# Attention, mixtures and two layers on eight cores: the attention's rounds become single calls in one order, a wait for the logits moves two units on, and half the forget products change engine

## The chip, the cores and the metric

The kernel runs on the eight cores of one Trainium2 chip. Each core takes 16 of the 128 batches and works alone. The metric is the device time in microseconds of the slowest core.

## The reference

x has 128 batches of 32 tokens with 128 features, cond has 64 numbers per batch. Four blocks follow each other, each added to x:

```python
x = x + L0_attn(L0_cond(x, cond))      # adapter of rank 32, layer norm, 16 heads of 64 with rope, softmax over 32 tokens
x = x + L0_ffn(L0_cond2(x, cond))      # modulated linear map, 8 experts (top 2 by softmax) and a shared one, silu gates, hidden 256
x = x + L1_attn(L1_cond(x, cond))      # attention among the 16 heads of a token; then a recurrence over the 32 tokens:
                                       #   h_kk = f h_kk + b k k^T, h_kv = f h_kv + b k v^T, o = solve(h_kk + diag(lamb), q) h_kv
x = x + L1_ffn(L1_cond2(x, cond))      # generated weights, rms norm, 8 experts (top 2), output added to its input
```

f = sigmoid(x Wf + delta) is the forget factor of a head at a token, b = sigmoid(x Wbet). The reference solves the 8x8 systems with 30 steps of conjugate gradients, the kernel with an elimination.

## The kernel before

A core has 512 tokens: four tiles of 128 (4 batches each) in the first attention, and two chunks of 256 in all that follows. All arithmetic is float32. Every engine has its own list of instructions, runs it strictly in order, and waits on semaphores that the other engines raise. What is late in a list therefore stops all behind it.

**The attention** (`attention_phase`) is written as a pipeline of turns t = -2 to 4 (`run`, `pipeline`). A turn does the adapter and norm of half t+2 (A), queries, keys and values of tile t+1 (Bq), scores and softmax of tile t (Cs) and the output of tile t-1 (Do); each engine has one `turn` function with its own order of these. In a turn VectorE does rope on the queries (a cosine product of 1024, two sine products of 512, an add of 640 elements, L489 to L505), the maximum and subtract of the scores (L561, L564), rope on the keys, the sum and reciprocal (L604, L607), four transposes of the probabilities (L544) and the residual x1 (L613). GpSimd adds the other 384 columns of rope (L452, L466), normalizes the probabilities (L474) and adds the output bias to x (L471), which is read tile by tile behind all weights on the SyncE queue. ScalarE copies PSUM to SBUF (queries L419, keys L425, values L430, outputs L416) and does the exponential (L408). TensorE's projections are at L240, transposes of queries and keys at L323 and L345, scores at L281, probabilities times values at L315, output projection at L336.

**The rest** (`mixing_phase`) hangs pieces into the turns through `mixing(t, place)`, which calls `beside`: gates of the modulations at (1, "start") on TensorE (L1022), `styles` at (0, "sum") and `demodulations`, `softplus_in` at (1, "start") on VectorE (L1986, L1993 to L1974, L2002), the first experts' units from turn 4. Behind the last turn comes `then()`, a list of single calls in a hand or planned order. An expert is two units of 128 hidden columns; a unit is `unit_up` (two products of 128x256, L971, L972, into one of three banks in rotation), `unit_silu` on ScalarE, `unit_mul` on VectorE (L1953), `unit_down` on TensorE (L992); `expert_scale` (ScalarE) weighs an expert's output and `expert_add` (GpSimd, L1894) adds it, or `unit_sum` on TensorE (L1001). Units 0 to 35 are the first layer's (18 per chunk), 36 to 67 the second's. Between them lie the head attention (`k_...`) and the recurrence (`m_...`) of both chunks, and the generated map (`s_...`). `m_own_forgets(c, n)` (L2166) builds, for half n of chunk c, the forgets times a mask, 16 heads of 32 steps; `m_forgets` multiplies them on TensorE (L1150) and `m_span` scans the result (L2231). `unit_up(36)` waits for `s_dve raw`, VectorE's copy of the logits out of PSUM (L2386), whose bank unit 38 will write.

Of the kernel before, what the change touches and what calls it, by code (L numbers as in the profile page):

```python
# [23 lines left out]
P = 128  # L24
# [16 lines left out]

NORMAL_TURNS = -2, 0
# [47 lines left out]
def attention_phase(nc, ctx, dram, ps, x1, arena, load_rest):  # L90
# [22 lines left out]
    x_in = arena([P, 2, D])  # L113
    xb = arena([P, 2, D])
# [42 lines left out]
    loaded_w = sem("loaded_w")  # L157
    LOADS, LOADS_W = 16, 3 * 16
# [7 lines left out]
    x_read = [sem("x_read_even"), sem("x_read_odd")]  # L166
    e_pool = Steps(sem("bias_pool"), "xb")
    a_pool = Steps(sem("adapter_pool"), "veps0 rstd0 veps1 rstd1")
    q_pe = Steps(sem("q_pe"), "q")
    b_pe = Steps(sem("qk_pe"), "k qT kT")  # L170
    b_dve = Steps(sem("rope_dve"), "qc qs1 qs2 qa kc ks1 ks2 ka")
    b_pool = Steps(sem("rope_pool"), "q k")
    b_act = Steps(sem("qk_act"), "qT k0 k1")
    c_pe = Steps(sem("scores_pe"), "v scores")
    c_act = Steps(sem("scores_act"), "v exp")
    c_dve = Steps(sem("softmax_dve"), "max sub sum rsum")
    c_pool = Steps(sem("softmax_pool"), "probs")
    d_dve = Steps(sem("out_dve"), "probsT x1")
    d_pe = Steps(sem("out_pe"), "pv y")
    d_act = Steps(sem("out_act"), "oT")  # L180

# [5 lines left out]
    psS, psA = ps[:, 6, :], ps[:, 7, :]  # L187

# [6 lines left out]

    def pipeline(stages):


        def turn(t, u, k):
            stages(t, u, k, 0 <= t + 2 < HALVES, *(0 <= t + d < TILES for d in (1, 0, -1)))  # L200

        return turn

    def run(turn):
        for t in range(-2, TILES + 1):
            turn(t, t % 2, t // 2)

    def sync(sp):
# [6 lines left out]
        for dst, name in ((w_qkv, "w_qkv"), (tables, "tables"), (w_out, "w_out")):  # L215
            load(dst, dram[name], loaded_w)
        load_rest(sp)

        def turn(t, u, k, A, Bq, Cs, Do):
            if 0 <= t + 2 < TILES:  # L220

                wait_if(sp, e_pool, "xb", t)
                sp.dma_start(x_in[:, u, :], dram["x"][bass.ds((t + 2) * P, P), :]).then_inc(x_read[u], 16)
        run(pipeline(turn))

    def tensor(pe, mixing):


        pe.wait_ge(loaded, LOADS)
        nc.tensor.matmul(psX[0:2 * AH, 0:B], w_dgb[:], condT[:], start=True, stop=True).then_inc(s_pe("dg"), 1)  # L230

        def up_gates():
            for i in range(2):
                last = nc.tensor.matmul(psY[:, i * B:(i + 1) * B], w_ugb[:, i, :], condT[:], start=True, stop=True)
            last.then_inc(s_pe("ug"), 1)

        def projected(bank, tile, part):

# [5 lines left out]
        def queries(tile):  # L244
            if not 0 <= tile < TILES:
                return
# [3 lines left out]

            if tile == 0:

                pe.wait_ge(*s_act.done("ugb"))
            pe.wait_ge(*a_act.done(f"xnT{tile % 2}", tile // 2))
            wait_if(pe, b_act, "qT", tile - 1)
            projected(psX, tile, 0).then_inc(q_pe("q"), 1)

        def values(tile):
            if tile == 0:

                pe.wait_ge(*a_act.done("xnT1"))

            wait_if(pe, c_act, "v", tile - 1)
            wait_if(pe, d_act, "oT", tile - 2)
            projected(psZ, tile, 2).then_inc(c_pe("v"), 1)

        def normalized(ta, i):

            pe.wait_ge(*a_dve.done(f"xn{tile_or_last(ta, i)}", ta))
            nc.tensor.transpose(adapter_bank(ta, i)[:, AT + i * P:AT + (i + 1) * P], xn[:, i, :], ident).then_inc(a_pe(f"xnT{i}"), 1)  # L270
# [2615 lines left out]
```

## Time and profile before

| | |
|---|---|
| median of 3 runs | 309.08 us (309.07 to 309.73) |
| profiled execution, own time | 307.79 us |
| its span on the slowest core, core 7 | 306.2 us |
| spans of the eight cores | 302.0 to 306.2 us |
| busy on core 7: TensorE, VectorE, ScalarE, GpSimd | 243.2, 194.1, 120.8, 48.2 us |
| granted TensorE clock, mean of core 7 | 0.897 of full |
| chain that ended last, by engine | PE 56%, DVE 19%, issue 12%, ACT 7% |

In the profile PE is TensorE's matmuls, DVE VectorE, ACT ScalarE, POOL GpSimd. A granted clock of 1.00 is 2.4 GHz, of 0.50 is 1.2 GHz; a value between is a stretch with both. The busy shares over the whole span say little here, as the kernel has stages with different limits; the stretches below are the ones to read. All rows are of core 7.

### The profile page before, as it was taken

To read this page: it belongs to the slowest core of one execution; us is meant where nothing else is said; L and a number is where in the kernel's file an instruction comes from. 1 tells how busy PE (TensorE), PEld (TensorE's weight loads), DVE (VectorE), ACT (ScalarE), POOL (GpSimd) and SP (SyncE) were. 2 spreads that over 40 slices of the span, in tenths; PEclk is the share of its full clock that TensorE was granted. 3 is DMA by queue.
4 is the path that set the end of the run, shared out by engine and by line. 5 is a ranking of instruction groups with operands and counts; after the bars stand their busy time and mean duration, and the time that the engine had idled before them with its cause. 6 is when DMAs were issued, how large, how long until landed. Compare 5 with 4: busy or idle time off the path is not lost.

```text
span 306.2 us, 7520 instructions; the slowest of 8 cores (302.0 to 306.2 us)
## 1 busy us (share of the span) xinstructions
PE 243.2 (79%) x2635; PEld 191.2 (62%) x2635; DVE 194.1 (63%) x475; ACT 120.8 (39%) x283; POOL 48.2 (16%) x64
## 2 busy tenths in 40 slices
PE   4689868379989999898979710497894899999994
PEld 2524534365768989687966610475484577778894
DVE  0238752879766444598845999988778776532431
ACT  2011442034553754759345350003432254434743
POOL 7104231052400031321002000000001000000113
PEclk9999998679999999999997765597599599999998
DMA  6999940000000000130000000000000000000001
GB/s 150 309 348 305 317 139 2 0 0 12 4 0 2 0 2 0 19 50 0 2 2 4 2 2 0 1 2 2 3 4 0 2 2 2 2 0 3 0 3 34
DMA packets 7825, 13.28 MB, mean 43 GB/s; under 512 B 4087, under 2 KB 6685, under 8 KB 7021
## 3 DMA queue, kind: packets, MB, share of 16 engines
q1 hardware_dynamic: 7789, 12.81, 14.0%
q8 instruction: 22, 0.36, 0.5%
q14 instruction: 14, 0.11, 0.1%
HBM read 12.29 MB, written 0.51 MB: 42 GB/s over the span
## 4 chain that ended last, share of the span: by engine, by line
PE 56%; DVE 19%; issue 12%; ACT 7%; POOL 2%; DMA 1%; DVEq 1%; ACTq 0%; POOLq 0%
PE ps L992 9%; PE ps L971 9%; PE ps L972 8%; PE ps L240 5%; PE ps L1094 2%; PE ps L336 2%; PE ps L1174 2%; PE ps L1117 2%; DVE shared L544 2%; DVE shared L2286 2%; DVE shared L489 2%; DVE shared L495 2%; ACT shared L1502 1%; DVE late L2300 1%; PE ps L1202 1%
## 5 line engine op out<-in xcount | busy, mean ns | idle before, releaser
L1953 DVE TENSOR_TENSOR p_hid<-p_sil,ps 128x256 f32<-128x256 f32 x68 | 27.4, 416 | 30.9 <-ACT p_sil L1502 21.8
L1502 ACT ACTIVATE p_sil<-ps 128x256 f32<-128x256 f32 x68 | 25.2, 384 | 31.7 <-PE ps L972 27.8
L1094 PE MATMUL ps<-w_ident,shared 128*128 128x128 f32 x128 | 16.7, 293 | 19.2 <-DVE shared L2142 19.0
L1094 PEld LDWEIGHTS ps<-w_ident,shared 128*128 128x128 f32 x128 | 16.0, 207 | 19.8 <-issue 19.8
L240 PE MATMUL ps<-shared 128*128 128x512 f32 x48 | 27.5, 708 | 0.9 <-ACT shared L393 0.7
L1502 ACT ACTIVATE p_scaled<-ps,p_cw 128x128 f32<-128x128 f32 x68 | 21.1, 364 | 11.5 <-PE ps L992 10.1
L971 PE MATMUL ps<-p_yT,w_w 128*128 128x256 f32 x72 | 22.8, 400 | 2.1 <-DVE p_hid L1953 1.3
L1502 ACT ACTIVATE shared<-ps 128x256 f32<-128x256 f32 (+4 forms) x26 | 9.2, 383 | 37.6 <-PE ps L1135 18.3
L972 PE MATMUL ps<-p_yT,w_w 128*128 128x256 f32 x72 | 22.3, 393 | 0.0
L971 PE MATMUL ps<-p_xnT,w_w_up 128*128 128x256 f32 x64 | 20.6, 406 | 0.1
L1502 ACT ACT_TABLE_LOAD x13 | 16.7, 1283 | 8.7 <-PE ps L972 7.1
L972 PE MATMUL ps<-p_xnT,w_w_up 128*128 128x256 f32 x64 | 20.0, 395 | 0.0
L992 PEld LDWEIGHTS ps<-w_w,p_hid 128*128 128x128 f32 x144 | 19.0, 191 | 1.4 <-issue 0.5
L1894 POOL TENSOR_TENSOR p_res<-p_res,p_scaled 128x256 f32<-128x256 f32 x16 | 12.0, 748 | 50.1 <-ACT p_scaled L1502 49.8
L992 PE MATMUL ps<-w_w,p_hid 128*128 128x128 f32 x144 | 19.6, 277 | 0.0
L992 PE MATMUL ps<-w_w_dn,p_hid 128*128 128x128 f32 x128 | 18.3, 280 | 0.5 <-ACT p_scaled L1502 0.5
L1906 POOL TENSOR_TENSOR p_rz<-p_ms,p_half 128x2 f32<-128x2 f32 x2 | 1.8, 918 | 106.6 <-DVE p_ms L2376 106.6
L992 PEld LDWEIGHTS ps<-w_w_dn,p_hid 128*128 128x128 f32 x128 | 16.7, 191 | 2.9 <-issue 2.3
L240 PEld LDWEIGHTS ps<-shared 128*128 128x128 f32 x48 | 9.6, 218 | 11.2 <-issue 11.0
L972 PEld LDWEIGHTS ps<-p_yT,w_w 128*128 128x128 f32 x72 | 14.3, 198 | 2.1
L971 PEld LDWEIGHTS ps<-p_yT,w_w 128*128 128x128 f32 x72 | 12.1, 194 | 4.7 <-issue 3.9
L315 PE MATMUL ps<-shared 128*64 128x128 f32 x128 | 9.5, 310 | 6.2 <-DVE shared L544 6.2
(250 smaller groups left out, 478.0 us busy)
## 6 DMA issues: line engine op xcount, KB each, us to landing
w_w<-w SPq DMA_DIRECT2D x1, 2304.0 KB
w_w_up<-w_up SPq DMA_DIRECT2D x1, 2048.0 KB
shared<-w_qkv SPq DMA_DIRECT2D x1, 1536.0 KB, 8.6
late<-early_rows SPq DMA_DIRECT2D x1, 1183.0 KB, 11.2
w_w<-w SPq DMA_DIRECT2D x1, 1152.0 KB
w_w_dn<-w_dn SPq DMA_DIRECT2D x1, 1024.0 KB
shared<-w_out SPq DMA_DIRECT2D x1, 512.0 KB, 10.4
w_own_heads<-own_heads SPq DMA_DIRECT2D x1, 256.0 KB
```

What stands on the lines that cost most here:

```text
L240: last = nc.tensor.matmul(bank[:, j * 512:(j + 1) * 512], xnT[:, tile, :], w_qkv[:, part * INNER + j * 512:part * INNER + (j + 1) * 512], ...
L315: last = nc.tensor.matmul(psZ[h % 2 * HD:(h % 2 + 1) * HD, h // 2 * P:(h // 2 + 1) * P], v[:, (u + 1) % 2, h * HD:(h + 1) * HD], pbd[:, h, ...
L336: last = nc.tensor.matmul(psS[:, 0:P], oT[:, p, :], w_out[:, p, :], start=(p == 0), stop=(p == PAIRS - 1))
L489: nc.vector.tensor_tensor(rc[:, i, :].rearrange("p (h f) -> p h f", f=HD), psum.rearrange("p (h f) -> p h f", f=HD), cos[:].unsqueeze(1).b ...
L495: nc.vector.tensor_tensor(rs[:, i, :].rearrange("p (h f) -> p h f", f=HD)[:, :, out], psum.rearrange("p (h f) -> p h f", f=HD)[:, :, other ...
L971: nc.tensor.matmul(bank[:, 0:CH], wa, x_in, start=True, stop=True)
L972: nc.tensor.matmul(bank[:, CH:2 * CH], wb, x_in, start=True, stop=True).then_inc(up, 1)
L992: last = nc.tensor.matmul(ps[:, bank, n * P:(n + 1) * P], tile_(hid[:, u % RING, :], n), weights, start=(which == 0 and n == 0), stop=(whi ...
L1094: last = nc.tensor.matmul(tile_(M_BANK[c][0], n), weighted[:, at:at + D], ident[:], start=(o == 0), stop=(o == H1 - 1))
L1502: return nc.scalar.activation(out_, in_, func, **kw)
L1894: tt(total, before, scaled[:, at % 2, :], ALU.add).then_inc(acc, 1)
L1953: tt(hid[:, u % RING, :], sil[:, u % RING, :], UP_BANK[u % RING][:, CH:2 * CH], ALU.mult).then_inc(mul, 1)
```

## The change

The turns of the attention are gone. Each piece is a function of its own (`a_keys`, `a_rope`, `a_probsT`, `a_y` and so on), with its waits, and each engine has one list of single calls from the first to the last instruction, in which the attention's pieces, the modulations and the units stand mixed. No product of the attention is added or removed. What differs:

- keys are projected, roped and transposed ahead of queries; the values of tile t+1 must be out of their bank before `a_pv(t)`;
- `styles()` stands behind tile 1's first rope product, `demodulations()` behind tile 1's subtract, `softplus_in()` and `softplus()` among the first units;
- the attention's last pieces (tile 3's softmax and its outputs, `a_y(2)`) stand among units 0 to 9 of the first layer;
- x is read with one DMA of 256 KB ahead of the early weights, into four tiles in which GpSimd adds the bias in place;
- the order of the calls in all later parts is new too, such as `m_gate_rank(1)` ahead of `s_early(0)` and `m_gate(1)` behind `unit_sum(19)`.

Two waits or operations change. In `unit_up` the wait for the logits' copy goes from unit 36 to unit 38. And the second half of the forgets is 16 activations on ScalarE in place of one product on VectorE. The core of the diff, on TensorE:

```diff
@@ tensor: unit_up
                 pe.wait_ge(*s_act[c].done("znT"))
-                if c == 0:
-                    pe.wait_ge(*s_dve[0].done("raw"))
+            elif u == FIRST[CHUNKS] + 2:
+                pe.wait_ge(*s_dve[0].done("raw"))
@@ tensor: m_forgets
-            pe.wait_ge(*g_dve[c].done(f"fm{n}"))
+            pe.wait_ge(*(g_act if n else g_dve)[c].done(f"fm{n}"))
@@ scalar
+        def m_own_forgets(c):
+            act.wait_ge(*g_dve[c].done("fb"))
+            if c:
+                act.wait_ge(*m_pe[c - 1].done("fa1"))
+            for h in range(H1):
+                last = copy(fm[:, 1, h, :], own_later[:], scale=fb[c][:, 0, H1 + h:H1 + h + 1])
+            last.then_inc(g_act[c]("fm1"), 1)
@@ sync
         for dst, name in ((w_qkv, "w_qkv"), (tables, "tables"), (w_out, "w_out")):
             load(dst, dram[name], loaded_w)
+        load(xb, dram["x"].rearrange("(t p) d -> p t d", p=P), x_read)
         load_rest(sp)
@@ tensor, the waits of two of the new functions
+        def a_pv(t):
+            pe.wait_ge(*d_dve.done("probsT", t))
+            pe.wait_ge(*v_act.done("v", min(t + 1, TILES - 1)))
+            wait_if(pe, d_act, "oT", t - 1)
...
+        def a_y(t):
+            pe.wait_ge(*d_act.done("oT", t))
+            pe.wait_ge(*c_dve.done("sub", min(t + 1, TILES - 1)))
+            wait_if(pe, y_dve, "x1", t - 1)
...
```

TensorE's new list up to unit 9, and VectorE's up to unit 3:

```
TensorE: a_dg a_ug a_down(0) a_fold(0) a_up(0) a_sum(0) a_turn(0,0) a_turn(0,1) a_keys(0) a_down(1) a_queries(0)
 a_fold(1) a_up(1) a_qkT(0,1) a_values(0) a_sum(1) a_keys(1) a_qkT(0,0) a_turn(1,0) a_turn(1,1) a_scores(0)
 a_queries(1) a_qkT(1,1) gates sums a_keys(2) a_values(1) a_qkT(1,0) a_scores(1) a_pv(0) a_queries(2) a_qkT(2,1)
 a_values(2) a_y(0) a_keys(3) a_qkT(2,0) a_pv(1) a_scores(2) a_queries(3) a_y(1) key_demodulation a_qkT(3,1)
 key_demodulation_rows a_qkT(3,0) f_x1T(0) a_values(3) f_y(0) a_scores(3) a_pv(2) unit_up(0) unit_up(1) f_r0(0)
 unit_up(2) a_y(2) unit_up(3) unit_down(0) unit_down(1) unit_up(4) unit_up(5) a_pv(3) unit_down(2) unit_down(3)
 unit_down(4) unit_up(6) unit_down(5) unit_up(7) unit_up(8) unit_up(9) a_y(3) ...
VectorE, from tile 1 on (r: rope of tile, 1 keys or 0 queries): r(1,1) c, a_norm(1,1), squared_weights, r(1,1) s1 s2 a,
 a_max(0) a_sub(0), r(1,0) c, styles, r(1,0) s1 s2 a, a_total(0) a_over(0), r(2,1) c s1 s2, a_probsT(0), r(2,1) a,
 a_max(1) a_sub(1), demodulations, a_total(1), r(2,0) c, a_over(1), r(2,0) s1 s2 a, a_probsT(1) a_x1(0), r(3,1) c s1 s2 a,
 a_max(2) a_sub(2), r(3,0) c s1 s2 a, a_total(2) a_x1(1) a_over(2) f_xm(0) a_probsT(2) f_yT(0) a_max(3) a_sub(3)
 a_total(3) a_over(3) f_logits(0) unit_mul(0) unit_mul(1) a_probsT(3) unit_mul(2) f_weights(0) softplus_in unit_mul(3) ...
```

On ScalarE the second half's forgets stand behind unit 35's silu, ahead of `m_value(0)` and `expert_scale(16)`, `expert_scale(17)`; for chunk 1 behind `m_queries(0)`, ahead of `m_value(1)` and `m_key_rows(1)`.

## Rows read from the trace of the kernel before

**Rows 1.** The page: VectorE, granted clock and DMA rate in 40 slices of 7.65 us

```profile
DVE  0238752879766444598845999988778776532431
...
PEclk9999998679999999999997765597599599999998
...
GB/s 150 309 348 305 317 139 2 0 0 12 4 0 2 0 2 0 19 50 0 2 2 4 2 2 0 1 2 2 3 4 0 2 2 2 2 0 3 0 3 34
```

**Rows 2.** Busy of PE, PEld, DVE, ACT, POOL by stretch; then PEclk, DMA share, GB/s

```profile
20.09:92.95 72.86, 57.63 (x552) 38.76 (x551) 52.20 (x95) 24.08 (x29) 19.76 (x20) 0.91 0.30 94
93.51:167.14 73.63, 69.17 (x630) 60.77 (x630) 44.07 (x107) 42.65 (x105) 12.16 (x16) 0.98 0.05 8
167.14:242.29 75.15, 45.36 (x976) 35.39 (x975) 65.85 (x169) 20.46 (x58) 2.58 (x3) 0.73 0.01 2
242.29:302.36 60.07, 58.51 (x449) 49.17 (x448) 28.46 (x97) 30.25 (x83) 5.23 (x8) 0.97 0.01 4
```

**Rows 3.** Waits of VectorE from 16 to 93.6: us in total, times, longest

```profile
DVE p_style L1986 <- PE ps L1022: 6.4, 1, 6.4
```

**Rows 4.** VectorE in time order, attention: start us, us, line, operation, tiles, [idle before]

```profile
34.93 1.31 DVE L505 TENSOR_TENSOR shared<-shared 128x640 f32<-128x640 f32 x1 [0.58 <-DVE shared L495]
...
49.16 0.52 DVE L1986 TENSOR_SCALAR p_style<-ps,w_vecs 128x16 f32<-128x16 f32 x3 [6.42 <-PE ps L1022]
...
73.44 1.28 DVE L495 TENSOR_TENSOR shared<-ps,shared 128x512 f32<-128x512 f32 x2
74.90 0.83 DVE L505 TENSOR_TENSOR shared<-shared 128x640 f32<-128x640 f32 x1 [0.17 <-DVE shared L495]
75.64 0.68 DVE L561 TENSOR_REDUCE p_mx<-ps 128x16 f32<-128x512 f32 x1
...
77.10 1.21 DVE L489 TENSOR_TENSOR shared<-ps,shared 128x1024 f32<-128x1024 f32 x1
```

**Rows 5.** The same view, three more stretches

```profile
42.00:62.00 20.00, 11.92 (x122) 8.41 (x124) 10.55 (x27) 3.23 (x4) 3.85 (x4) 0.75 0.02 5
130.00:150.00 20.00, 18.57 (x123) 16.74 (x122) 17.68 (x29) 14.15 (x34) 4.01 (x5) 1.00 0.14 21
270.00:290.00 20.00, 19.63 (x128) 16.84 (x128) 6.56 (x23) 11.74 (x31) 1.70 (x3) 1.00 0.00 1
```

**Rows 6.** TensorE in time order, attention and first units

```profile
58.80 3.45 PE L315 MATMUL ps<-shared 128*64 128x128 f32 x30 [6.23 <-DVE shared L544]
...
79.65 2.02 PE L336 MATMUL ps<-shared 128*128 128x128 f32 x16 [0.41 <-ACT shared L416]
...
94.02 0.59 PE L972 MATMUL ps<-p_yT,w_w 128*128 128x256 f32 x2
94.45 0.59 PE L971 MATMUL ps<-p_yT,w_w 128*128 128x256 f32 x2
```

**Rows 7.** Groups of ScalarE by form, and VectorE's second product of the forgets

```profile
L1502 ACT ACTIVATE p_sil<-ps 128x256 f32<-128x256 f32 x68 | 25.2, 384 | 31.7 <-PE ps L972 27.8 <-DVE p_hid L1953 3.7
...
L1502 ACT ACTIVATE p_ex<-p_s 128x16 f32<-128x16 f32 x4 | 0.9, 216 | 0.0
...
166.56 0.69 DVE L2171 TENSOR_TENSOR shared<-shared,w_own_later 128x512 f32<-128x512 f32 x1
```

**Rows 8.** TensorE, then VectorE, in time order, around unit 36

```profile
239.53 1.02 PE L1135 MATMUL ps<-shared,w_g 128*8 128x256 f32 x2
...
242.29 1.22 PE L971 MATMUL ps<-p_xnT,w_w_up 128*128 128x256 f32 x2
243.30 1.06 PE L972 MATMUL ps<-p_xnT,w_w_up 128*128 128x256 f32 x2
244.16 1.06 PE L971 MATMUL ps<-p_xnT,w_w_up 128*128 128x256 f32 x2
...
240.08 0.16 DVE L2386 COPY p_p<-ps 128x16 f32<-128x16 f32 x1
...
246.35 0.42 DVE L1953 TENSOR_TENSOR p_hid<-p_sil,ps 128x256 f32<-128x256 f32 x1 [2.41 <-ACT p_sil L1502]
```

More of the change, by code:

```diff
@@ L242, in projected, with a_queries @@
             return last
[L244 to L246 removed]
+        def a_queries(tile):
             if tile == 0:
@@ L947, in tensor @@
     def tensor(pe):
+        a_dg, a_ug, a_down, a_fold, a_up, a_sum, a_turn, a_queries, a_keys, a_values, a_qkT, a_scores, a_pv, a_y = attend["tensor"](pe)
         def unit_up(u):
@@ L1497, in tensor @@
-        return beside, then
+        a_dg()
+        a_ug()
+        a_down(0)
+        a_fold(0)
+        a_up(0)
+        a_sum(0)
+        a_turn(0, 0)
+        a_turn(0, 1)
+        a_keys(0)
+        a_down(1)
+        a_queries(0)
+        a_fold(1)
+        a_up(1)
+        a_qkT(0, 1)
+        a_values(0)
+        a_sum(1)
+        a_keys(1)
+        a_qkT(0, 0)
+        a_turn(1, 0)
+        a_turn(1, 1)
+        a_scores(0)
+        a_queries(1)
+        a_qkT(1, 1)
+        gates()
+        sums()
@@ new lines, in tensor @@
+        a_keys(2)
+        a_values(1)
+        a_qkT(1, 0)
+        a_scores(1)
+        a_pv(0)
+        a_queries(2)
+        a_qkT(2, 1)
+        a_values(2)
+        a_y(0)
+        a_keys(3)
+        a_qkT(2, 0)
+        a_pv(1)
+        a_scores(2)
+        a_queries(3)
+        a_y(1)
+        key_demodulation()
+        a_qkT(3, 1)
+        key_demodulation_rows()
+        a_qkT(3, 0)
+        f_x1T(0)
+        a_values(3)
+        f_y(0)
+        a_scores(3)
+        a_pv(2)
+        unit_up(0)
@@ new lines, in tensor @@
+        m_states(0, 0, 1)
+        m_states(0, 1, 0)
+        m_states(0, 1, 1)
+        m_keys(0)
+        m_gate_rank(0)
+        m_gate(0)
+        k_mix(1, 0, 0)
+        k_mix(1, 0, 1)
+        k_mix(1, 1, 0)
+        k_mix(1, 1, 1)
+        k_y(1)
+        m_forget_logits(1)
+        m_project_k(1)
+        m_project_v(1)
+        m_queries(0)
+        m_forgets(1, 0)
+        m_key_query(0)
+        m_outputs(0, 0)
+        m_outputs(0, 1)
+        m_forgets(1, 1)
+        m_states(1, 0, 0)
@@ new lines, in scalar @@
+        m_squares(0)
+        m_planes(0)
+        unit_silu(35)
+        m_own_forgets(0)
+        m_value(0)
+        expert_scale(16)
+        expert_scale(17)
+        m_key_rows(0)
+        k_x2T(1)
+        k_kxdup(1)
+        m_keep(0, 0, 0)
+        m_keep(0, 0, 1)
+        m_keep(0, 1, 0)
+        k_scores(1, 0)
+        m_keep(0, 1, 1)
+        m_keys(0)
+        m_gate_rank(0)
+        k_scores(1, 1)
+        k_exp(1, 0)
+        k_exp(1, 1)
+        k_y2T(1)
+        m_gate(0)
+        m_tanh(1)
```

2149 lines of the change are left out of this document (1056 added, 1093 removed).

## The prediction

> **What bounds the kernel now.** I read four views, in this order. First the page's slices, to see where VectorE is full and where TensorE's clock is low [rows 1]. Then the busy time of each engine in four stretches, cut at events of the kernel: VectorE's first rope product, the first expert unit, the last down product of the first layer, and unit 36, the second layer's first [rows 2]. The reader is to see a different limit in each. In the units (93.51 to 167.14 and 242.29 to 302.36) TensorE is busy 69.17 of 73.63 us and 58.51 of 60.07: those stretches move but hardly shrink. From 167.14 to 242.29 VectorE is busy 65.85 of 75.15. In the attention, 20.09 to 92.95, no engine is full: VectorE has 52.20 of 72.86, TensorE 57.63. There the engines wait for each other, and an order can win. Third, VectorE's waits there name the largest place: 6.4 us before the styles [rows 3]. Fourth, the instructions in time order show why [rows 4]. VectorE comes to `styles()` in turn 0, ahead of tile 0's softmax sum, but TensorE issues `gates()` only at the start of turn 1; so VectorE has nothing before 49.16. The demodulation chain and `softplus_in` then stand ahead of tile 0's transposes, and TensorE waits 6.23 us for these at `a_pv` of tile 0 (58.80) [rows 6], with the granted clock at 0.75 over 42 to 62 us [rows 5].
>
> **Part 1, the attention in one order.** Nothing is removed, so the sum is about waits. Needed before `yT` of chunk 0 is what VectorE did from 20.09 to 92.95, 52.20 us [rows 2], less what the new order puts behind `yT`: tile 3's maximum and subtract (1.46, from 75.64 to 77.10 in tile 2 [rows 4]) and its sum and reciprocal, at most as much. That leaves about 49.5 us. Dependent pairs add some 0.2 each (the sine products end at 74.72, the add that needs them starts at 74.90 [rows 4]); with about 15 such pairs, 3 us. 20.1 + 49.5 + 3 gives 72.6 as VectorE's floor for `yT`. TensorE's floor for the first unit: 57.63 us less `a_y(2)`, now behind unit 2 (2.02 [rows 6]), after 20.09, is 75.7. It includes time at the lower clock level that a denser order gives back.
> Then I walked through the new lists by hand with durations of such rows. `styles()` now stands behind tile 1's first rope product, with `gates()` done by 38.5 us, the demodulations behind tile 1's subtract, and keys come before queries, so each rope finds its projection ready. Where I still find VectorE waiting it is short: about 0.5 at the second rope of tile 0, 1 at the second adapter half's statistics. TensorE waits about 1 us for tile 0's transposes and 1 for GpSimd's share of the rope. `yT` comes at about 75, and the first unit, behind `a_scores(3)` and `a_pv(2)`, at 75.4. Adding 1.6, since GpSimd and VectorE run beside each other more often (one rope add took 1.31 beside it, another 0.83 [rows 4]), gives 77. Before it is 93.51 [rows 2]: **−16.5**. Ends: 72.6 (floor) gives −21; if half of VectorE's 20.7 us of idle time stays, 84 gives −9.5. I take 77, as the walk has both engines' orders in it.
> The load of x moves ahead of the weights as one transfer of 256 KB. The first slices of the page move 305 to 348 GB/s, and loads end in the sixth slice, before 46 us [rows 1]; at that rate it costs 0.8 us. What needs the loads behind it comes well after they land, so I take 0; without that cover, 0.8.
> **Part 2, the attention's tail among the units.** Behind the first unit TensorE had `a_pv(3)` and `a_y(3)`, now it has `a_y(2)` too: +2.0 in a stretch where it is 94% busy. Tile 3's maximum, subtract, sum and transposes go into VectorE's queue between the first products of units, and units 3 to 5 wait for these; VectorE is busy 44.07 of 73.63 there [rows 2], so this delay of a few us can be partly caught up. Two exponentials (`k_exp`) are now neighbours on ScalarE, which saves a pair of table loads, and `softplus`, now apart from the logits' exponential, costs a pair. Net for the part: **+1.5** (0 to +5).
> **Part 3, half the forgets on ScalarE.** VectorE loses two products of 512 elements, the one at 166.56 and its like, 0.69 each [rows 7]: −1.4 at most, where VectorE bounds. ScalarE gets 16 activations of 32 elements, twice. No such row exists. The nearest are 216 ns for 16 elements and 384 for 256 [rows 7], so 3.5 to 6.1 us each time, nearest to the first. Behind the first batch on ScalarE stand `m_value(0)`, scales 16 and 17, and through these GpSimd's last add, `k_x2T(1)` on TensorE and `k_xk(1)` on VectorE. But unit 35's silu is now ahead of the batch, so the batch lies beside `m_forgets` and three down products. I put the last scale between 1 us earlier and 3 us later than before, counted from the forget logits. Behind the second batch are `m_value(1)` and the key rows, for which `m_states(1)` waits; TensorE comes there about as late. Net **−0.5** (−1.4 to +4).
> **Part 4, the third unit waits for the logits.** TensorE's queue shows the gate's first product at 239.53 and unit 36 behind the gate at 242.29, while VectorE copied the logits at 240.08 [rows 8]. So unit 36 didn't wait for the logits: the gate stood before it. The moved wait alone is worth nothing; moving `m_gate(1)` behind unit sum 19 and `m_gate_rank(1)` ahead of `s_early(0)` lets unit 36 start at about 239.6. VectorE's 2.41 us idle before unit 36's product (246.35) go with it. The gate's work returns, at the higher level some 1 us. I take **−2.0** (−2.7 to 0). Late next is ScalarE's table load before the first silu, then TensorE itself.
>
> **The sum.** −16.5 + 1.5 − 0.5 − 2.0 = −17.5. The profiled execution has a span of 306.2 and an own time of 307.79, so 1.6 lie around it: 288.7 and 290.3. The median, 309.08, is 1.3 above the profiled execution's own time; from it, 291.6.
>
> **Rivals.**
> A, half the gain: the lists are fixed, and one late item stops all behind it. For it speaks that `a_pv(0)` stands ahead of `a_queries(2)` and waits for tile 0's transposes and tile 1's values, and that these transposes stand ahead of tile 2's rope add. If each of tiles 1 to 3 loses 2 to 4 us this way, `yT` comes near 84. Against it: VectorE has something to do nearly everywhere in the list. It gives 300, between 296 and 304.
> B, slower: the lower clock level. The units' pairs start 0.43 apart at 2.4 GHz (94.02, 94.45 [rows 6]) and 0.86 at 1.2 GHz (243.30, 244.16 [rows 8]). It decides from 17.5 us of the higher level's work on done at the lower: then the gain is gone. For it: the granted clock is 0.75 where TensorE has gaps, and new gaps would be in new places. Against: the dense stretches are at 1.00 (130 to 150, 270 to 290 [rows 5]), and the attention gets denser, not thinner. If 25 us were hit: 317.
> The Trainium skill, page "TensorE: Matmul & The Clock Gate", section "Wait — 56ns, not 53.3ns?", has a rule against every change that makes matmuls denser on eight cores: once three cores of a die run dense matmuls, the die drops to 13/16 of the clock. Rows 5 have 1.00 where TensorE is fullest, so the trace disagrees; by the rule the units would take 1.23 times as long, case B by another road.
> C, more than the forecast: VectorE's floor, the higher level throughout 42 to 62, and 2 us won in the recurrent stretch. It gives 285.
> D, the change doesn't do what it says for the logits: by rows 8 their wait wasn't the one that ended last. Should the gate then come back on the path, part 4 is 0 and the total 293.6; it lies within the forecast.
>
> **How the numbers follow.** Forecast (with D) 0.66, A 0.18, B 0.04, C 0.12. The forecast's own range is 287 to 296. For 8 in 10 I reach into C and most of A: 285 to 302. Faster by over 0.2% (about what a measurement of this kernel can tell from no change) is the forecast, C and nearly all of A: 0.95. Within 0.2%: 0.01. Slower: 0.04.
>
> **What would show each step.** Right: first unit at 75 to 79, no wait of VectorE above 2 us between its first rope product and `yT`, none of TensorE above 2 at the first `a_pv`, granted clock near 1 in 42 to 62; the first layer's units in 72 to 76 us; the 16 activations below 4 us and the last scale no later, counted from the forget logits; unit 36 straight behind the router product. Wrong: VectorE waiting for projections in tiles 2 and 3 (A), pairs of units 0.86 apart in the first layer (B), or VectorE idle for over 3 us before `k_xk(1)` with ScalarE in its batch (part 3). The forecast fails most likely in my hand walk, where each wait hangs on the one before.

## The result, and the profile after

The changed kernel takes 297.58 us (median of four runs, 297.30 to 297.72; a fifth took 297.02) against 309.4 for the kernel before on the same chips: ratio 0.9606, 95% interval 0.957 to 0.964. The forecast was 291.6: the gain is 11.8 us and not 17.5. In some executions the clock of a whole die is down and the time some per cent longer; these are left out of all ratios, and of the times of the kernels below. The profiled execution has an own time of 297.3 and a span of 295.8 on its slowest core, core 2, so 10.4 less than the span of before.

Page of the kernel after, VectorE, granted clock and DMA rate in 40 slices of 7.4 us (before: [rows 1]):

```profile
DVE  0238869897783247987559999877465884623321
...
PEclk9999979999999999999986757975755599999999
...
GB/s 134 312 338 316 230 298 8 1 3 3 2 0 2 0 1 37 33 2 0 4 2 4 0 0 1 4 0 3 4 2 1 0 1 2 2 2 2 18 2 18
```

Cuts at the same events as in [rows 2], on core 2, but for the first stretch, which runs on to the first unit (in [rows 2] it ends with `yT`, here at 77.0). Busy of PE, PEld, DVE, ACT, POOL; then granted clock, DMA share, GB/s:

```profile
20.71:78.02 57.31, 50.06 (x535) 33.20 (x534) 48.73 (x90) 22.00 (x26) 18.65 (x19) 0.97 0.41 120
78.02:150.48 72.46, 70.26 (x648) 60.99 (x647) 46.00 (x112) 45.10 (x118) 13.54 (x17) 1.00 0.05 8
150.48:231.04 80.56, 50.54 (x970) 38.12 (x971) 62.67 (x161) 24.58 (x78) 2.39 (x3) 0.67 0.01 2
231.04:291.50 60.46, 58.99 (x452) 49.78 (x453) 29.93 (x104) 30.90 (x85) 5.06 (x7) 0.96 0.01 4
```

The attention shrinks as meant: VectorE is busy 48.73 of 57.31 us there (52.20 of 72.86 before), at a granted clock of 0.97. The third stretch grows. It has as many TensorE instructions as before (970 and 976), but TensorE is busy 50.54 us with them where it was 45.36, at a granted clock of 0.67 where it was 0.73. In the second stretch the clock is 1.00 with TensorE busy for 97% of it on eight cores; the 13/16 of the Trainium skill (page "TensorE: Matmul & The Clock Gate", section "Seeing it yourself") doesn't show here either.

Measured by five events on the slowest core of each profile (core 7 before, core 2 after):

| stretch | before | after | change | forecast |
|---|---|---|---|---|
| start to first unit | 93.51 | 78.02 | -15.5 | -16.5 |
| to the end of the first layer's last down product | 73.6 | 72.4 | -1.3 | +1.5 |
| to chunk 1's x2 turned | 1.85 | 3.85 | +2.0 | } |
| to unit 36 (recurrent stretch) | 73.3 | 76.8 | +3.5 | } -2.5 |
| to the end | 63.9 | 64.8 | +0.9 | } |
| sum (spans) | 306.2 | 295.8 | -10.4 | -17.5 |

The view of the cores shows that core 2 alone doesn't tell it. Span and mean granted clock of after:

```profile
core 0: 290.7 us, clock 0.916
core 1: 294.5 us, clock 0.895
core 2: 295.8 us, clock 0.896
core 3: 294.5 us, clock 0.901
core 4: 291.8 us, clock 0.904
core 5: 290.0 us, clock 0.927
core 6: 294.2 us, clock 0.890
core 7: 289.8 us, clock 0.927
```

All eight have their first unit at 77.35 to 78.24 and x2 turned at 153.6 to 154.5. Then they part: cores 0, 4, 5 and 7 reach unit 36 after 71.1 to 72.4 us, cores 1, 2, 3 and 6 after 75.8 to 76.8. The metric is the slowest core, so it takes the second kind. Which cores are quick changes from one execution to the next: in the other four of this kernel none to two cores end below 292 us, not always the same ones. Where they part is seen in TensorE's queue. Core 2, from chunk 1's second forget product to the map (columns: start us, us, engine, line, operation, tiles, shapes, count, [idle before, releaser]):

```profile
204.39 2.08 PE L1057 MATMUL ps<-shared,w_same_batch 128*128 128x512 f32 x2
206.39 2.87 PE L1081 MATMUL ps<-shared,w_w 32*32 32x48 f32 x127
210.03 3.08 PE L1081 MATMUL ps<-shared,w_w 32*32 32x48 f32 x126 [0.77 <-issue]
213.82 0.37 PE L1081 MATMUL ps<-shared,w_w 32*32 32x48 f32 x3 [0.72 <-issue]
...
214.74 1.02 PE L1042 MATMUL ps<-shared,w_g 128*8 128x256 f32 x2
215.69 1.22 PE L1130 MATMUL ps<-p_x2T,w_ident 128*128 128x256 f32 x2
```

and the same on core 7:

```profile
205.10 6.03 PE L1081 MATMUL ps<-shared,w_w 32*32 32x48 f32 x253
211.58 0.33 PE L1081 MATMUL ps<-shared,w_w 32*32 32x48 f32 x3 [0.45 <-issue]
...
212.21 0.60 PE L1042 MATMUL ps<-shared,w_g 128*8 128x256 f32 x2
212.73 0.70 PE L1130 MATMUL ps<-p_x2T,w_ident 128*128 128x256 f32 x2
```

The 256 small products are `m_states` of chunk 1. On core 2 they come in three pieces, with gaps in which nothing that the profile shows is waited for ("issue"), and behind them the large products take 1.7 times what they take on core 7: TensorE has gone to its lower level, 1.2 GHz, and stays there through the whole map to unit 38. The small products take the same at either level, so they don't show when it fell; the granted clock does. Core 2, PE busy and then the granted clock:

```profile
207.98:211.40 3.42, 2.65 (x120) 1.00 0.02 5
211.40:213.10 1.70, 1.70 (x81) 0.50 0.00 0
```

So the fall lies inside the second piece, behind the first gap and ahead of the second. Core 7, without the first gap, keeps 1.00 until 220.3, 8.4 us behind the states. In the kernel before the same 256 lie in one or two pieces, and all eight cores are at 1.00 in the 6 us behind them. Here is core 7 of before:

```profile
221.99 5.99 PE L1174 MATMUL ps<-shared,w_w 32*32 32x48 f32 x256
227.91 0.70 PE L1223 MATMUL ps<-p_x2T,w_ident 128*128 128x256 f32 x2
```

The second loss, the handover from the last down product to x2 turned, is on all cores (3.6 to 4.2 us, 1.85 before). VectorE and ScalarE of core 2 at the end of the first layer:

```profile
155.00 0.42 DVE L2007 TENSOR_TENSOR shared<-ps,p_style 128x256 f32<-128x256 f32 x1 [2.72 <-PE ps L917]
```

```profile
146.74 3.49 ACT L1443 ACTIVATE shared<-w_own_later,shared 128x32 f32<-128x32 f32 x16
150.13 1.52 ACT L1443 ACTIVATE p_values<-ps 32x256 f32<-32x256 f32 x4
151.67 1.14 ACT L1443 ACTIVATE p_scaled<-ps,p_cw 128x128 f32<-128x128 f32 x4
```

The last line is scales 16 and 17; GpSimd's last add and x2 turned follow it. ScalarE's batch of forgets is as short as estimated, 3.49 us, but it stands in front of them, and the last down product had ended at 150.4.

### The profile page after: what moved, and what is told of

Its sections match the earlier page's. It is cut to its first block, busy times and chain, and to the rows that moved or that the text cites. A ratio compares the mean times of both kernels' runs of the same rounds, so it can differ in the third digit from the quotient of the medians.

```text
span 295.8 us, 7575 instructions; the slowest of 8 cores (289.8 to 295.8 us)
## 1 busy us (share of the span) xinstructions
PE 243.0 (82%) x2635; PEld 189.5 (64%) x2635; DVE 190.3 (64%) x473; ACT 126.3 (43%) x315; POOL 48.2 (16%) x64
## 4 chain that ended last, share of the span: by engine, by line
PE 57%; DVE 17%; issue 13%; ACT 6%; POOL 3%; DMA 1%; DVEq 1%; POOLq 0%; ACTq 0%
PE ps L876 9%; PE ps L897 8%; PE ps L877 8%; PE ps L263 6%; PE ps L320 3%; ACT shared L1443 3%; PE ps L1081 2%; PE ps L917 2%; DVE shared L2275 2%; DVE shared L511 1%; DVE late L2289 1%; PE ps L912 1%; PE ps L297 1%; PE ps L1109 1%; DVE shared L2131 1%
## 5 line engine op out<-in xcount | busy, mean ns | idle before, releaser
L1001 PE MATMUL ps<-w_ident,shared 128*128 128x128 f32 x128 | 17.3, 298 | 13.0 <-DVE shared L2131 13.0
L263 PE MATMUL ps<-shared 128*128 128x512 f32 x48 | 26.4, 681 | 0.0
L1001 PEld LDWEIGHTS ps<-w_ident,shared 128*128 128x128 f32 x128 | 16.5, 212 | 13.7 <-issue 13.7
L876 PE MATMUL ps<-p_yT,w_w 128*128 128x256 f32 x72 | 22.2, 390 | 0.2
L877 PE MATMUL ps<-p_yT,w_w 128*128 128x256 f32 x72 | 21.4, 379 | 0.0
L897 PE MATMUL ps<-w_w,p_hid 128*128 128x128 f32 x144 | 20.2, 278 | 0.7 <-issue 0.4
L897 PEld LDWEIGHTS ps<-w_w_dn,p_hid 128*128 128x128 f32 x128 | 16.8, 191 | 2.2 <-issue 1.4
L397 POOL TENSOR_TENSOR shared<-shared 128x384 f32<-128x384 f32 x8 | 12.2, 1524 | 27.5 <-DVE shared L436 27.1
L1443 ACT ACTIVATE shared<-ps 128x256 f32<-128x256 f32 (+4 forms) x26 | 8.9, 378 | 16.3 <-PE ps L917 5.9
L877 PEld LDWEIGHTS ps<-p_yT,w_w 128*128 128x128 f32 x72 | 13.7, 190 | 1.9
L877 PEld LDWEIGHTS ps<-p_xnT,w_w_up 128*128 128x128 f32 x64 | 12.9, 201 | 2.0
## 6 DMA issues: line engine op xcount, KB each, us to landing
shared<-x SPq DMA_DIRECT2D x1, 256.0 KB, 12.8
```

The lines of the kernel that those rows point to most:

```text
L263: last = nc.tensor.matmul(bank[:, j * 512:(j + 1) * 512], xnT[:, tile, :], w_qkv[:, part * INNER + j * 512:part * INNER + (j + 1) * 512], ...
L397: nc.gpsimd.tensor_tensor(rot[:, i, POOL_ROPE], rc[:, i, POOL_ROPE], rs[:, i, POOL_ROPE], ALU.add).then_inc(r_pool[i]("a"), 1)
L876: nc.tensor.matmul(bank[:, 0:CH], wa, x_in, start=True, stop=True)
L877: nc.tensor.matmul(bank[:, CH:2 * CH], wb, x_in, start=True, stop=True).then_inc(up, 1)
L897: last = nc.tensor.matmul(ps[:, bank, n * P:(n + 1) * P], tile_(hid[:, u % RING, :], n), weights, start=(which == 0 and n == 0), stop=(whi ...
L1001: last = nc.tensor.matmul(tile_(M_BANK[c][0], n), weighted[:, at:at + D], ident[:], start=(o == 0), stop=(o == H1 - 1))
```

## Experiments

Two theories of the missing 6 us. T: the batch on ScalarE costs 2 us of handover, and the lower level of TensorE behind the states costs some 5 us on the slowest cores. R: the new order of the later calls is to blame. All kernels are edits of after; times are medians, with the ratio to the kernel before on the same chip.

**1 and 2. Forgets back on VectorE**, both chunks, or chunk 0's alone:

```diff
@@ scalar
-        m_own_forgets(0)
-        m_own_forgets(1)      # stays in the second kernel
@@ vector
         m_key(0)
+        m_own_forgets(0, 1)
...
         m_norm_step(1, "w0")
+        m_own_forgets(1, 1)   # not in the second kernel
```

> Both second halves of the forgets are VectorE's product again, ahead of the first scan (chunk 0) and behind w0 of the key norm (chunk 1); all else as after. Theory: ScalarE's batch of 3.5 us stands in front of scales 16 and 17, so TensorE turns chunk 1's x2 3.9 us behind its last down product where before it took 1.8. With the batch gone this gap is 1.8 to 2.0 again, and the time is 295.5 (2.0 less), if the rest stays. Rival: VectorE bounds there, its 0.69 us product comes back on the path twice and eats most of that: 296.9. Rival two: the second batch delays the states of chunk 1 as well; then the recurrent stretch is 2 us shorter on all cores too: 293.5.

> Only chunk 0's second half of the forgets is back on VectorE; chunk 1's stays on ScalarE. Theory: the first batch is the one that costs (scales 16 and 17 and GpSimd's last add wait behind it), the second has cover; so this gives all of what both back give: 295.5, with 1.8 to 2.0 us from the last down product to x2 turned. Rival (the second batch costs as well): it stays 1 to 2 us above the kernel with both back.

Both back: 296.3 us (296.01 to 296.56), ratio 0.9602, interval 0.957 to 0.964. Chunk 0's alone: 296.09, ratio 0.9603. The ratios don't part these from after (0.9606), though each run of these lies below each run of after (297.02 to 297.72). The trace is sharper: x2 is turned 2.8 us behind the last down product on every core, where after has 3.6 to 4.2. So the first batch costs 1.1 us on core 2 (0.8 to 1.4 on the others), the second nothing, and the theory's 2 us were too much: TensorE now waits 1.83 us for VectorE's product. The recurrent stretch is 75.6 to 76.9 us on all eight cores: no core takes the quick way here.

**3. The logits' wait back on unit 36:**

```diff
             elif g == 0:
                 pe.wait_ge(*s_act[c].done("znT"))
-            elif u == FIRST[CHUNKS] + 2:
-                pe.wait_ge(*s_dve[0].done("raw"))
+                if c == 0:
+                    pe.wait_ge(*s_dve[0].done("raw"))
```

> The wait for the logits' copy is back on unit 36; the order of after is kept. In the profile of after, unit 36 starts at 231.04 and the copy lies at 231.67. Theory: straight behind the router product unit 36 would now wait for the copy, 0.8 to 1.2 us, part of it won back as VectorE's product of unit 36 stands late in its queue: 298.0 (0.4 more). Rival: the moved wait is the gain of the unit's early start, 2 us: 299.6. Rival two: nothing at all, 297.6, since VectorE comes to unit 36's product later than that anyway.

298.16 us, ratio 0.9666, interval 0.963 to 0.970. Unit 36 now waits for the copy, as TensorE's queue of core 2 shows:

```profile
232.11 1.19 PE L875 MATMUL ps<-p_xnT,w_w_up 128*128 128x256 f32 x2 [0.89 <-DVE p_p L2374]
```

With the gate out of the way the moved wait is worth 0.9 us at unit 36. What it is worth in the time isn't settled: the medians are 0.6 us apart, the intervals of the two ratios overlap, and in this kernel all eight cores have the long recurrent stretch (77.0 to 77.6 us) while the rest takes what it took in after (64.7 to 65.0). In the kernel before the gate stood ahead of the wait [rows 8]; that it was worth nothing there is read from these rows, and no run tried it.

**4. The later calls in the order of before.** From the first head attention's mixes on, TensorE, ScalarE and VectorE keep the order of before; both forgets are on VectorE, the logits' wait on unit 36. It moves about 100 calls; the end of the recurrent stretch on TensorE stands for them:

```diff
@@ tensor
         m_states(1, 1, 1)
-        m_keys(1)
-        m_gate_rank(1)
         s_early(0)
         s_ogT(0)
+        m_keys(1)
...
         s_r1(0)
+        m_gate_rank(1)
+        m_gate(1)
         unit_up(36)
```

> The attention and the first layer's units as after; from the last stage of the first head attention on, TensorE, ScalarE and VectorE have the order of before, with both forget halves on VectorE and the logits' wait on unit 36. Theory: all of the gain is the attention's, the later order lost some of it. First unit at 78.0, last down of the first layer at 150.4, x2 turned 1.8 later, the recurrent stretch 73 to 74.3 on all eight cores as before, 63.9 from unit 36 to the end: 78.0 + 72.4 + 1.8 + 73.8 + 63.9 + 1.6 = 291.5. Rival (the later order with the early gate and the moved wait does gain its 2 to 2.5 us, and the loss sits in the handover from the attention): 299.5 or more.

300.3 us, ratio 0.9733, interval 0.970 to 0.977: my theory's 291.5 fell, and so did the thought that the old order would bring the old recurrent stretch. It is 75.4 to 79.1 us long, though it took 73.0 to 74.2 with the same calls in the same order before. The last down product comes 74.5 to 75.7 us behind the first unit, 2.1 later than in after. Core 0 of this run:

```profile
207.79 2.87 PE L1080 MATMUL ps<-shared,w_w 32*32 32x48 f32 x127
211.25 3.07 PE L1080 MATMUL ps<-shared,w_w 32*32 32x48 f32 x126 [0.60 <-issue]
215.32 0.37 PE L1080 MATMUL ps<-shared,w_w 32*32 32x48 f32 x3 [1.00 <-issue]
215.66 1.19 PE L1129 MATMUL ps<-p_x2T,w_ident 128*128 128x256 f32 x2
```

The same pieces of 127, 126 and 3 as in after, and the same lower level behind them. R is refuted: the new order, with the gate and the logits' wait in it, wins 4.0 us over this kernel behind the same attention (run 1, 296.3), and the recurrent stretch loses its level in either order.

**5 to 7. Work for nobody.** On the kernel of run 1, products of constants into an idle bank:

```diff
@@ tensor, "busy before states"
+        for _ in range(2):
+            nc.tensor.matmul(ps[:, 3, :], same_batch[:], own_heads[:], start=True, stop=True)
         m_queries(0)
...
+        for _ in range(1):
+            nc.tensor.matmul(ps[:, 3, :], same_batch[:], own_heads[:], start=True, stop=True)
         m_outputs(0, 0)
@@ tensor, "busy before znT"
+        for _ in range(3):
+            nc.tensor.matmul(ps[:, 3, :], same_batch[:], own_heads[:], start=True, stop=True)
         s_znT(0)
```

> The kernel with both forget halves back on VectorE, and three products more on TensorE, whose results nobody reads (one-matrix by constants, 512 columns, into a bank that is idle there): two ahead of chunk 0's queries, where TensorE waits 2.48 us, and one ahead of its first output product, where it waits 0.71. They add work and remove nothing. Theory: the later part of the recurrent stretch is long because TensorE runs it at the lower of its two levels after a thin stretch (granted 0.50 from 190 to 205), so these products bring the higher level back for the states and the map: recurrent stretch 71 to 73 us where it is 76.5, time 292.5. Rival (the order of the calls is what costs): the products only add their own time, one of them 0.3 to 0.5 us on the path: 296.7.

> The kernel with both forget halves back on VectorE, and three such idle products on TensorE ahead of the transposes of the normed z, where it waits 3.38 us for ScalarE. Three take 3.1 us at the lower level, so they fit the wait. Theory: units 36 to 38 then start at the higher level (pairs 0.43 apart where they are 0.86), which gives back 2 us: 294.3. Rival (the level doesn't follow what TensorE did there, or follows too late): 296.3, no change, or 0.3 slower where the products reach beyond the wait.

> Both sets of idle products: two and one ahead of the states of chunk 1, three ahead of the transposes of the normed z. Theory: both effects add, 76.5 less 4 to 5 us in the recurrent stretch and 2 in the first units: 290.5. Rival (order, not clock): 297.0. At the higher level three products take 1.6 us of the 3.4 us wait, so the second set may hold the level less well than alone: then 292.5.

295.94, 296.9 and 296.07 us (ratios 0.9597, 0.9612, 0.9599): none wins anything, yet each tells something. With the products ahead of the states the granted clock is 0.92 to 1.00 from 8 to 4 us ahead of them (0.50 in run 1), and cores 3, 4 and 5 need 71.0, 70.0 and 69.0 us for the recurrent stretch and end at 286.7 to 289.3. The others fall to 0.50 behind the states as before, and they set the time. So TensorE's work ahead isn't all. Ahead of the transposes the price was wrong: one such product is two records, so three take 5.5 us at the lower level, in a wait of 3.4. And the level of the first units matters little. On core 0 of the kernel with both sets unit 36 starts at the higher level, and TensorE then waits for VectorE:

```profile
222.64 0.68 PE L876 MATMUL ps<-p_xnT,w_w_up 128*128 128x256 f32 x2
...
227.35 1.48 PE L897 MATMUL ps<-w_w_dn,p_hid 128*128 128x128 f32 x8 [1.88 <-DVE p_hid L1946]
```

From there to the end it takes 64.6 us, where core 5 of the first of the three, with unit 36 at the lower level, takes 64.7. Over the second and third kernel it is 64.1 to 64.6 us on the six cores with unit 36 at the higher level, and 64.6 to 64.7 on the ten others.

**8. Chunk 0's second forget product on TensorE two calls later,** on the kernel of run 1:

```diff
@@ tensor
-        m_forgets(0, 1)
         k_x2T(1)
         k_kx(1)
+        m_forgets(0, 1)
```

> The kernel with both forget halves back on VectorE; on TensorE the product of chunk 0's second half stands behind the key map of chunk 1 (two calls later). In the profile of the kernel with both halves back, TensorE waits 1.83 us there for VectorE's product, ahead of turning chunk 1's x2: 2.8 us from last down to x2 turned, where before it took 1.8. Theory: the gap becomes 1.6 to 1.9 us and the rest moves with it: 295.4. Rival: VectorE bounds from there on and reaches its key product no earlier: 296.3.

296.3 us, no change. x2 is turned 2.3 us behind the last down product and not 2.8; what TensorE waits for there is now GpSimd's add, 2.30 us.

**9 and 10. The place of the states in TensorE's list.** The gaps come at the same products on every core, and they moved from 127 to 121 with the three products of run 5, which are six records. So I took them for ends of blocks of instructions, and moved the ends:

```diff
@@ tensor, on the kernel of run 1 (60 in the other kernel)
+        pe.wait_ge(mul, END[CHUNKS - 1])
+        for _ in range(112):
+            nc.tensor.matmul(UP_BANK[1][0:N, 0:16], own_heads[0:N, 0:N], own_heads[0:N, 0:16], start=True, stop=True)
         k_mix(1, 0, 0)
```

> The kernel with both forget halves back on VectorE, and 112 tiny products (32 by 32 by 16, result read by nobody) on TensorE where it waits 11.4 us ahead of the second head attention's mixes, so they cost nothing. What they change is where in TensorE's list the states of chunk 1 stand. In the trace the 256 small products of these states come in pieces of 127, 126 and 3, with 1.4 to 1.9 us of gaps between them in which TensorE waits for nothing that the profile shows; in the kernel before, in pieces of 141 and 115, with 0 to 0.5 us. Theory: the instructions arrive in blocks of 126 such products, a gap comes where two blocks end inside the states, and after more than 0.7 us of gaps the granted clock falls to 0.50 for the map. 112 more products move the ends to 15 and 141, as before: gaps below 0.5, granted clock 1.00 for the 6 us behind the states on all cores, recurrent stretch 71 to 72 us, time 291.5. Rival: the pieces and the clock come from what TensorE did in the 10 us ahead of the states; then nothing changes, 296.3.

> The same with 60 tiny products, the control: about the same work in the same wait, but the ends of the blocks move to 67 and 193, both inside the states. Theory: two gaps there, 1.2 to 1.9 us, clock 0.50 behind them on most cores, 296.3. Rival (the added work in the wait is what helps, or nothing does): the same time as with 112.

With 112: 294.45 to 294.79 us (three of six executions count), ratio 0.9537, interval 0.947 to 0.961. The interval overlaps that of run 1, but each of the three lies below each of run 1 (296.01 to 296.56). Seven cores need 70.3 to 71.0 us for the recurrent stretch and end at 287.8 to 289.4; core 1 needs 75.2. With 60: 295.01 us, ratio 0.955, five cores at 71.6 to 72.0 and three at 74.9 to 75.5. Core 7 and core 1 with 112:

```profile
204.94 5.81 PE L1081 MATMUL ps<-shared,w_w 32*32 32x48 f32 x256 [0.23 <-issue]
```

```profile
205.38 3.51 PE L1081 MATMUL ps<-shared,w_w 32*32 32x48 f32 x158
209.41 2.33 PE L1081 MATMUL ps<-shared,w_w 32*32 32x48 f32 x98 [0.52 <-issue]
```

The pieces didn't come where I had put them (141, and 67 and 193), since each product makes two records: 127 less 224 plus two blocks of 127 or 128 is 158, and 127 less 120 plus one is 134, which is what the traces show (134 and 122 with 60). So 60 was no control with two gaps but a case between: one gap, of 0.56 to 1.20 us on seven cores. TensorE's clock in the 8 us ahead of the states is 0.50 to 0.59 with 112, and 0.50 to 0.56 in run 1, so it isn't that the added work had brought the level up before. Gaps within the states and the granted clock of the 6 us behind them, by core:

| kernel | gaps, us (0: none above 0.15) | clock behind |
|---|---|---|
| before | 0 to 0.49 | 1.00 on eight |
| after, cores 0, 4, 5, 7 | 0.45 to 0.72 | 1.00 |
| after, cores 1, 2, 3, 6 | 0.76 to 1.49 | 0.50 |
| run 1 | 1.37 to 1.91 | 0.50 on eight |
| run 4 | 0.67 on core 7; 1.04 to 1.73 | 0.72; 0.50 on seven |
| run 5, cores 3, 4, 5 | 1.27, 0.54, 0 | 1.00 |
| run 5, the others | 1.64 to 2.10 | 0.50 |
| run 9 (112) | 0 to 0.42; 0.52 on core 1 | 1.00 on seven; 0.51 |
| run 10 (60) | 0 to 1.20 | 0.50 on three, 0.82 to 0.88 on five |
| run 12 | 0 to 0.25 | 1.00 on eight |

Between kernels the level goes with the gaps. Within one it isn't ordered by their sum: in run 10 a core with 1.20 us is at 0.87 and one with 0.64 at 0.50, and the 0.7 us that I had named as the limit parts nothing (0.52 fell on core 1 of run 9, 1.27 didn't on core 3 of run 5). The place of the first gap parts them better. Over all 14 profiled kernels, with eight cores each, the level in the 6 us behind the states is: without a gap ahead of record 247, 18 cores are at 1.00 and one at 0.82; with the first gap at record 134 to 164, 13 of 21 are at 1.00, four at 0.83 to 0.88 and four at 0.50 or 0.51; with the first gap at record 121 or 127, 70 of 72 are at 0.50. Place and size of the gaps go together there, so which of them counts isn't shown.

The trace also holds what the gaps wait for. Its list of DMA transfers has a kind "instruction". Their number in after, and with 112 products more (packets, MB, share):

```profile
q8 instruction: 22, 0.36, 0.5%
```

```profile
q8 instruction: 24, 0.39, 0.5%
```

Each is of 16 KB. With 60 they are 23, so they go with the length of TensorE's list (240 and 448 records more, with the weight loads). In all 14 traces there are 170 gaps in these states, and every one ends 2.2 to 2.9 us behind the start of such a transfer and 1.2 to 1.6 us behind its end: on core 2 of after one runs from 207.29 to 208.56 and the products go on at 210.03, the next from 211.32 to 212.57, and they go on at 213.82. By this timing the gaps are waits for the list itself.

**11. Chunk 1's gate back ahead of unit 36,** on the kernel of run 1:

```diff
@@ tensor
         m_keys(1)
-        m_gate_rank(1)
...
         s_r1(0)
+        m_gate_rank(1)
+        m_gate(1)
         unit_up(36)
@@ scalar
         s_znT(0)
+        m_keys(1)
+        m_gate_rank(1)
+        m_gate(1)
         s_e1(0)
```

> The kernel with both forget halves back on VectorE, and chunk 1's gate where it was before: its rank product and the gate itself on TensorE behind the router product and ahead of unit 36, ScalarE's copies for them ahead of the logits' exponential. The logits' wait stays on unit 38. Theory: unit 36 then stands behind the gate, 2.8 us from rank product to unit 36 as in the profile of before, less 1.0 for the rank product that no longer stands ahead of the map: 298.1 (1.8 more). Rival: VectorE sets the pace of the first units there (with the clock at the higher level from unit 36 on, TensorE waited 1.88 us for VectorE's product), so the earlier unit is worth little: 296.6.

298.09 us, ratio 0.9654, interval 0.961 to 0.970: 1.8 us more than run 1, as the theory had it. The recurrent stretch is 76.8 to 78.5 us.

**12. Together:**

```diff
@@ tensor, on the kernel of run 1
-        m_forgets(0, 1)
         k_x2T(1)
         k_kx(1)
+        m_forgets(0, 1)
...
+        pe.wait_ge(mul, END[CHUNKS - 1])
+        for _ in range(106):
+            nc.tensor.matmul(UP_BANK[1][0:N, 0:16], own_heads[0:N, 0:N], own_heads[0:N, 0:16], start=True, stop=True)
         k_mix(1, 0, 0)
...
+        for _ in range(2):
+            nc.tensor.matmul(ps[:, 3, :], same_batch[:], own_heads[:], start=True, stop=True)
         m_queries(0)
...
+        for _ in range(1):
+            nc.tensor.matmul(ps[:, 3, :], same_batch[:], own_heads[:], start=True, stop=True)
         m_outputs(0, 0)
```

> What the runs so far point to, together: both forget halves on VectorE; chunk 0's second forget product on TensorE behind chunk 1's key map (0.5 us earlier x2 there); 106 tiny products in the 11.4 us wait and the two and one idle products ahead of the states, so that the ends of the instruction blocks lie at 37 and 164 of the states' 256 products. With 112 tiny products alone seven cores of eight had the higher level behind the states and ended at 288 to 289, and the eighth, with a gap of 0.52 us, at 293. Theory (gaps and what TensorE did before both count towards the level): all eight cores keep the higher level, recurrent stretch 69 to 71 us, time 77.9 + 72.4 + 2.3 + 70.5 + 64.8 + 1.6 = 289.5. Rival: the idle products let the states run faster into the end of a block, the gap grows and one or more cores fall again; the slowest core sets the time: 294.5.

290.61 us (290.00 to 291.25 in six runs), ratio 0.9419, interval 0.938 to 0.946: 7 us less than after. In all six runs all eight cores end between 286.3 and 289.7. Core 5, whose predecessor in run 1 had three pieces:

```profile
205.70 5.74 PE L1081 MATMUL ps<-shared,w_w 32*32 32x48 f32 x256 [1.34 <-DVE shared L2215]
211.38 0.44 PE L917 MATMUL ps<-w_ident,shared 128*128 128x128 f32 x2
211.75 0.60 PE L1042 MATMUL ps<-shared,w_g 128*8 128x256 f32 x2
```

The recurrent stretch is 69.9 to 72.3 us on all cores, and 106 tiny and 3 large products that nobody reads are in it. The run joins three changes, so it doesn't say what each is worth. Where a gap is left, on cores 4 and 7, it lies at record 164, which this time was worked out ahead.

## Why the forecast missed by 6 us

The time of 297.58 us lies within the stated 285 to 302, but above the forecast's own 287 to 296 and where rival A was put (296 to 304). A's mechanism, one late item that stops all behind it in the attention, isn't in the traces: that the wide range held is luck.

**Part 1 held, with one wrong term.** First unit at 78.02 (forecast 77, bounds 72.6 and 84). No wait of VectorE between its first rope product and `yT` is above 1.42 us; the styles wait 0.53 where they waited 6.4 [rows 3]. TensorE waits 0.26 at the first `a_pv` (6.23 before), and the granted clock over 42 to 62 is 0.95 (0.75 in [rows 5]). The 1.6 us for GpSimd beside VectorE rested on a misread pair of rows. In the trace of before GpSimd runs beside the rope add of 0.83 us as well, here its product:

```profile
74.93 1.65 POOL L452 TENSOR_TENSOR shared<-shared 128x384 f32<-128x384 f32 x1 [5.87 <-DVE shared L495]
```

In after all eight adds take 0.82 or 0.83. VectorE did 48.0 us of work up to `yT` (49.5 in the sum), and its waits and short pauses make 8.4 us, where the walk to 75 left 5.4. So 77 came near partly by luck. The read of x moved ahead had no visible price beyond 0.6 us by which the first rope product comes later; its cause wasn't tried.

**Part 2 was near in what it priced and lacked an edit.** It had +1.5; the stretch shrank by 1.3. Run 4 has the attention's tail among the units and the old order behind them: 74.5 to 75.7 us where before has 72.4 to 73.6, so +2.1, near the forecast. The new order around the first head attention then gives 2.1 back, and I had costed that order at nothing.

**Part 3 was mis-sized.** I put the last scale between 1 us earlier and 3 later and took -0.5 for the part. Runs 1 and 2 show +1.1 for the first batch at x2 turned and nothing for the second. The estimate of 216 ns each was right (3.49 us for 16); what failed was "the batch lies beside `m_forgets` and three down products". It does, but those ended at 150.4, and behind the batch stood `m_value(0)` as well, 1.52 us: scales 16 and 17 end 2.4 us behind the last down product, where the last scale of before ended 0.8 behind it. Of the sign I had named for this, VectorE idle for over 3 us ahead of `k_xk(1)` with ScalarE in its batch, only the first half is there, at 2.72 us: the idle time runs from 152.3 to 155.0, and the batch had ended at 150.2.

**Part 4 held for its own edit.** Forecast -2.0; run 11 gives 1.8 back. Unit 36 comes straight behind the router product. Rival D, that the logits' wait does nothing, fits the kernel before; once the gate has moved, it is worth 0.9 us at the unit (run 3). "Late next is ScalarE's table load, then TensorE itself" fits core 2 of after: the load takes 1.28 us ahead of the first silu, VectorE waits 0.52 for it, and TensorE waits for nobody in units 36 to 40. With unit 36 at the higher level it is VectorE's product that is late, by the 1.88 us of run 7.

**The step that failed is an assumption that the sum doesn't name:** that TensorE runs the recurrent stretch at the level at which it ran it before. Rival B had the mechanism, a lower clock level in a new place, and priced it at 0.43 us for each pair of large products; but it asked whether the attention and the units get gaps, and the fall came in neither. It came behind 256 small products whose calls weren't touched. On the four cores that keep the level the stretch is 71.1 to 72.4 us, 1 to 2 under before, near what parts 3 and 4 have; on the others it is 3.4 to 5.7 us longer, and the metric is the slowest. Not all of that is the level: from the end of the states to unit 36 the four take 12.8 to 12.9 us and the others 16.3 to 16.8, so the level costs 3.4 to 4.0. With that the books close: parts 3 and 4 and the end miss 8.9 us together on core 2. Of these 5.7 lie between core 2 and core 7 (76.8 against 71.1): 4.0 the level, 1.0 the states, with the first gap, and 0.7 ahead of them. Then 2.0 are the handover (1.1 of it shown to be the batch), 0.9 the stretch to the end, where the gate's work now lies, and 0.3 are left.

**Shown and not shown.** Shown: the gaps lie at fixed records of TensorE's list, they move with the number of records ahead (worked out afterwards for runs 9 and 10, ahead for run 12), each ends behind a transfer of instructions, and kernels with small gaps keep the level behind the states while those with large ones lose it on most cores. A gap and the fall are seen on the same cores; that the gap causes the fall and not, say, both a third thing, rests on run 9 against run 1, which differ in tiny products some 35 us earlier alone. The size of a gap at the same record follows its transfer in part: with 112 products it took 1.26 us on core 1 (gap 0.52) and 1.36 on core 4 (0.42), but 0.97 on core 6 (0.15). At record 31 there is no gap, and the transfer ahead of it was in early: on core 0 of run 9 it ended at 200.6, and that record came at 205.0. Why one core falls and another with a gap of the same size and place doesn't is open.

## What to carry to other kernels

Where a kernel is timed by its slowest core, read a stretch on all cores: two groups of times for the same instructions on different cores mean that something other than the order parts them, and the core with the good time tells what the order is worth. Before taking work of hundreds of small products as unchanged, look for "issue" gaps in it, and for transfers of kind "instruction" just ahead of their ends; they depend on how many instructions stand ahead in the whole program, so an edit far away can bring or remove them, and a row of unread products in an idle place can move them. An engine that takes over work is priced by what stands behind it in its own list at that moment, not by its share of busy time.

## What the hardware showed that I had not expected

- TensorE's list arrives in pieces of 16 KB while it runs, and small products, at 23 ns each, can outrun it. Within the 256 small products of chunk 1's states two idle places lie 126 records apart, and each record has a weight load beside it, so about 256 instructions. Each gap is 0.15 to 1.22 us, and ends 1.2 to 1.6 us behind the end of a transfer. The Trainium skill, page "Advanced Engine Details and Errata", section "ISA Cache", has an instruction cache of two lines, each of 16 KB or 256 instructions. The spacing in the traces agrees, and so does the size of the transfers: 22 of them make 0.36 MB.
- The same states took 5.5 to 6.0 us without a visible gap, and 6.9 to 8.2 with two. What follows costs more: the fall from granted clock 1.00 to 0.50 made the way from the states to unit 36 3.4 to 4.0 us longer in after.
- The lower level at the start of the second layer costs little (64.7 us to the end against 64.1 to 64.6, runs 6 and 7). At the higher level TensorE waits 1.88 us there for VectorE's product (run 7).
